# Earlier loads and weight turns, another order of TensorE's work in a beat, and residual sums on TensorE in the last stage

**Trace summary.** How to read it: one execution, slowest core, us unless ns; L and a number is a source line. 1 busy time by engine, 2 the same in 40 slices (tenths; PEclk the granted TensorE clock), 3 DMA queues, 4 the chain that set the end, 5 groups by cost and what they waited for, 6 DMA issues and landing times. The chain is left out here.

```text
span 769.2 us, 13209 instructions
## 1 busy us (share of the span) xinstructions
PE 584.5 (76%) x3718; PEld 311.0 (40%) x3718; DVE 494.9 (64%) x1327; ACT 446.7 (58%) x945; POOL 246.0 (32%) x454
## 2 busy tenths in 40 slices
PE   3167999997997997997899799798209998999600
PEld 2044333333332332333333233233109888888500
DVE  3068998985985985896897588571203444444387
ACT  4026888875874885795696586486104444445333
POOL 6010010223214124025033113114443655555554
PEclk9999999998998998999899899799658999999855
DMA  1594122023123123114012201000032222222183
GB/s 32 150 287 122 48 64 84 24 67 105 26 64 91 43 62 92 27 40 132 22 43 82 73 23 54 18 2 17 13 94 76 64 67 62 63 62 66 45 232 95
DMA packets 54215, 54.46 MB, mean 71 GB/s; under 512 B 8286, under 2 KB 37514, under 8 KB 54164
## 3 DMA queue, kind: packets, MB, share of 16 engines
q1 hardware_dynamic: 48372, 44.19, 20.5%
q0 software_dynamic: 4416, 8.53, 3.2%
q10 hardware_dynamic: 1376, 1.13, 0.5%
HBM read 29.01 MB, written 24.81 MB: 70 GB/s over the span
## 5 line engine op out<-in xcount | busy, mean ns | idle before, releaser
L642 DVE TENSOR_REDUCE mneg<-s_psum 128x1 f32<-128x512 f32 x512 | 325.7, 685 | 89.7 <-PE s_psum L809 50.1
L546 ACT ACTIVATE pt<-st_psum 128x512 f32<-128x512 f32 x512 | 279.7, 598 | 84.7 <-PE st_psum L825 78.6
L825 PE MATMUL st_psum<-qs,ks 64*128 64x512 f32 x512 | 200.3, 467 | 33.4 <-ACT pt L546 28.7
L809 PE MATMUL s_psum<-ks,qs 64*128 64x512 f32 x512 | 205.5, 475 | 25.6 <-DVE mneg L642 16.1
L895 PE MATMUL pv_psum<-pt,vst 128*16 128x512 f32 x1024 | 142.1, 630 | 0.0
L809 PEld LDWEIGHTS s_psum<-ks,qs 64*128 64x128 f32 x512 | 83.3, 193 | 141.0 <-DVE mneg L642 107.7
L825 PEld LDWEIGHTS st_psum<-qs,ks 64*128 64x128 f32 x512 | 81.3, 191 | 76.6 <-ACT pt L546 62.5
L1098 ACT ACTIVATE hid<-h_psum,b1c 128x256 f32<-128x256 f32 x144 | 57.1, 474 | 70.2 <-PE h_psum L1204 68.2
L1061 POOL DMA_INDIRECT results<-res,goal_now x72 | 71.6, 994 | 33.9 <-issue 33.9
L1211 PE MATMUL y_psum<-w2t,hid 128*128 128x128 f32 x576 | 73.3, 281 | 0.0
L1211 PEld LDWEIGHTS y_psum<-w2t,hid 128*128 128x128 f32 x576 | 69.1, 195 | 0.8 <-ACT hid L1098 0.2
(11 more groups left out here) (161 smaller groups left out, 688.6 us busy)
## 6 DMA issues: line engine op xcount, KB each, us to landing
parts<-high SPq DMA_DIRECT2D x32, 256.0 KB, 3.0
ks<-parts SPq DMA_DIRECT2D x128, 48.0 KB
qs<-parts SPq DMA_DIRECT2D x128, 48.0 KB
lot<-sent SPq DMA_DIRECT2D x37, 132.0 KB
parts<-low SPq DMA_DIRECT2D x16, 256.0 KB, 3.1
got<-results SPq DMA_DIRECT2D x16, 256.0 KB, 5.2
xres<-in_L_attn_x_dram SPq DMA_DIRECT2D x8, 256.0 KB, 6.7
pt<-in_L_ffn_W_dram SPq DMA_DIRECT2D x1, 2048.0 KB, 15.5
```

Of the source, the lines that this page charges most:

```text
L546: nc.scalar.activation(pt[:, n % PT_SLOTS, (g + 2) % 4, :], st_psum[:, k % ST_BANKS, :], ACT.Exp, scale=SCALE).then_inc(exp_done, 1)
L642: nc.vector.tensor_reduce(mneg[:, (n // 4) % 2, at:at + 1], s_psum[:, k % S_BANKS, :], AX_X, ALU.max, negate=True).then_inc(max_done, 1)
L809: mm(s_psum[:, k % S_BANKS, :], qs[rows, c, P * (n % 4):P * (n % 4) + P], ks[rows, c, g, :], start=True, stop=True).then_inc(s_made, 1)
L825: mm(st_psum[:, k % ST_BANKS, :], ks[rows, c, g, P * (n % 4):P * (n % 4) + P], qs[rows, c, :], start=True, stop=True).then_inc(st_made, 1)
```

**Timings so far.**

| what | us |
|---|---|
| median of three runs (lowest, highest) | 771.77 (769.48, 771.97) |
| the profiled execution, its own time | 771.83 |
| its span in the trace | 769.2 |
| TensorE busy | 584.5 (76%) |
| VectorE busy | 494.9 (64%) |
| ScalarE busy | 446.7 (58%) |
| TensorE busy between 20 and 40 us | 1.3 |
| TensorE busy between 200 and 300 us, at a granted clock of 0.93 | 88.3 |
| ScalarE's blanking of `ks` (line 594) | 3.7, from 6.75 to 10.45 |
| one copy of a turned piece of W1 on ScalarE (line 589) | 0.59 |
| sixteen transposes of weights (line 928), at 50.83 and at 66.31 | 3.66 and 1.99 |
| issue of W1's load, issue to landing (median of W1 and W2) | 40.04, 15.5 |
| last issue of the first quad's Q loads ends | 27.5 |

**Computes.**

```python
def _layernorm(x):                      # no scale or shift
    return (x - mean(x)) / sqrt(var(x) + 1e-5)

def attn(x):                            # (8, 512, 128), H = 16, hd = 8
    Q, K, V = proj(Wq, bq), proj(Wk, bk), proj(Wv, bv)
    attn = softmax(einsum('bhqd,bhkd->bhqk', Q, K) / sqrt(hd))
    return einsum('bhqk,bhkd->bhqd', attn, V) @ Wo.T + bo

def ffn(tgt):                           # E = 8, F = 512
    top_v, top_i = top_k(einsum('bsd,ed->bse', tgt, Wr) + br, 2)
    router_w = softmax(top_v) placed at the two chosen experts
    h = relu(einsum('bsd,efd->bsef', tgt, W1) + b1)
    o = einsum('bsef,edf->bsed', h, W2) + b2
    tgt2 = einsum('bsed,bse->bsd', o, router_w)
    return (tgt + tgt2 normalized) * gamma + beta

x = x + attn(_layernorm(x))
x = x + ffn(_layernorm(x))
```

**Patch.** The load of the second batch of x and those of W1 and W2 are issued at the start instead of after K and Q have come back. The sixteen pieces of W1 and W2 are turned two a beat in beats -8 to -1 instead of four a beat in beats 2 to 5. ScalarE blanks its two quads of `ks` after beat -10 instead of before the beats, and the bias columns are made in beat -9 instead of -12. In a beat TensorE makes all eight score matmuls, then the whole side task, then PV; before, the side task (the first half of it for V and O) stood after the fourth score matmul, and the second half after the eighth. ScalarE empties side tasks after its fourth exponential instead of its third. From the second batch on, Q's parts are stored two beats later. In the last stage TensorE sums the two results of each token in a bank of `h_psum` by two matmuls with the identity, and VectorE adds the residual to that bank in one operation instead of two.

```diff
@@ -118,7 +118,7 @@
 
 def expert_weights(T):
 
-    return range(4 * (T - 2), 4 * (T - 2) + 4) if 2 <= T < 6 else ()
+    return range(2 * (T + 8), 2 * (T + 8) + 2) if -8 <= T < 0 else ()
 
 
 def tiles(b, j=0, count=TILES):
@@ -306,11 +306,14 @@
             sp.dma_start(xres[:, 0:TILES, :], x_tiles[:, 0]).then_inc(x0_loaded, 16)
             for n, w in enumerate((Wk, Wq, Wv, Wo)):
                 sp.dma_start(wraw[:, n, :], w).then_inc(w_loaded, 16)
+            sp.dma_start(xres[:, TILES:2 * TILES, :], x_tiles[:, 1]).then_inc(x1_loaded, 16)
             for n, v in enumerate((bk, bq, bv)):
                 sp.dma_start(bcols[:, n:n + 1], v.rearrange("(d a) -> d a", a=1)).then_inc(b_loaded, 16)
             sp.dma_start(borow, bo.rearrange("(a d) -> a d", a=1)).then_inc(b_loaded, 16)
             sp.dma_start(wrraw, Wr).then_inc(b_loaded, 16)
             sp.dma_start(brrow[:], br.rearrange("(a d) -> a d", a=1)).then_inc(b_loaded, 16)
+            sp.dma_start(w1raw, W1.rearrange("e (c p) d -> p (e c) d", p=P)).then_inc(w1_loaded, 16)
+            sp.dma_start(w2raw, W2.rearrange("e p f -> p e f")).then_inc(w2_loaded, 16)
 
             def store_parts(w, b):
                 sp.wait_ge(side_done, SIDE["KQ"[w], b] + 1)
@@ -344,7 +347,7 @@
                         .then_inc(shift_in, 16)
                 if (b := once(T, -13)) is not None:
                     store_parts(0, b)
-                if (b := once(T, -10)) is not None:
+                if (b := once(T, -10 if T < 0 else -8)) is not None:
                     store_parts(1, b)
                 if (q := per_quad(T, -6)) is not None and q >= QUADS:
                     load_parts(q, 0)
@@ -355,9 +358,6 @@
                         load_parts(q, 1)
                         if q + 1 < QUADS:
                             load_parts(q + 1, 0)
-                    sp.dma_start(xres[:, TILES:2 * TILES, :], x_tiles[:, 1]).then_inc(x1_loaded, 16)
-                    sp.dma_start(w1raw, W1.rearrange("e (c p) d -> p (e c) d", p=P)).then_inc(w1_loaded, 16)
-                    sp.dma_start(w2raw, W2.rearrange("e p f -> p e f")).then_inc(w2_loaded, 16)
                     sp.dma_start(b1raw, b1.rearrange("e (c p) -> (e c) p", p=P)).then_inc(b1_loaded, 16)
                     for b in range(2, B):
                         sp.dma_start(xres[:, TILES * b:TILES * b + TILES, :], x_tiles[:, b]).then_inc(x_loaded, 16)
@@ -548,14 +548,9 @@
                     if g == 1 and (b := once(T, 34)) is not None:
                         act.wait_ge(gap_done, b + 1)
                         nc.scalar.activation(gexp[:], gap[:], ACT.Exp).then_inc(gexp_done, 1)
-                    if g == 2:
-                        for kind, of in early_tasks(T):
-                            if kind != "V":
-                                take_side(kind, of)
                     if g == 3:
                         for kind, of in early_tasks(T):
-                            if kind == "V":
-                                take_side(kind, of)
+                            take_side(kind, of)
 
                 if (b := once(T, -16)) is not None:
 
@@ -590,11 +585,12 @@
 
             act.wait_ge(b_loaded, 96)
             act.wait_ge(ident_ready, 1)
-            for c in range(2, QUADS):
-                nc.scalar.copy(ks[:, c], ident[:, SHIFT_ROW:P:32].unsqueeze(2).to_broadcast([P, 4, S]))\
-                    .then_inc(rows_blank, 1)
             for T in range(FIRST_BEAT, LAST_BEAT + 1):
                 beat(T)
+                if T == -10:
+                    for c in range(2, QUADS):
+                        nc.scalar.copy(ks[:, c], ident[:, SHIFT_ROW:P:32].unsqueeze(2).to_broadcast([P, 4, S]))\
+                            .then_inc(rows_blank, 1)
             store_tails(act, 1)
             kept.count_turns("scalar", act, table_ready)
 
@@ -694,7 +690,7 @@
                 maxima(T, 3)
                 for kind, of in early_tasks(T):
                     take_early(kind, of)
-                if T == -12:
+                if T == -9:
                     take_columns()
                 if (b := once(T, -18)) is not None and b > 0:
                     if b == 1:
@@ -830,13 +826,6 @@
                 src, w = (xt[:, of % 2], 2) if kind == "V" else (ot[:], 3)
                 return mm(side_psum[:, 0, P * j:P * j + P], src[:, P * j:P * j + P], wt[:, w, :], start=True, stop=True)
 
-            def second_half(kind, of):
-
-                if kind in ("V", "O"):
-                    for j in range(2, TILES):
-                        ins = tokens_of(kind, of, j)
-                    ins.then_inc(side_made, 1)
-
             def side(kind, of):
                 i = SIDE[kind, of]
                 bank = side_psum[:, 0, :]
@@ -856,9 +845,8 @@
                 elif kind in ("K", "Q"):
                     ins = mm(bank, wt[:, "KQ".index(kind), :], xt[:, of % 2], start=True, stop=True)
                 elif kind in ("V", "O"):
-                    for j in range(2):
-                        tokens_of(kind, of, j)
-                    return
+                    for j in range(TILES):
+                        ins = tokens_of(kind, of, j)
                 elif kind == "OT":
                     for j in range(TILES):
                         ins = nc.tensor.transpose(bank[:, P * j:P * j + P], onorm[:, j, :], ident[:])
@@ -901,18 +889,16 @@
                 scores_t(T, 0)
                 scores(T, 1)
                 scores_t(T, 1)
-                for kind, of in early_tasks(T):
-                    side(kind, of)
                 scores_t(T, 2)
                 scores(T, 2)
                 scores_t(T, 3)
                 scores(T, 3)
                 for kind, of in early_tasks(T):
-                    second_half(kind, of)
+                    side(kind, of)
                 values(T)
                 for kind, of in late_tasks(T):
                     side(kind, of)
-                if T == -12:
+                if T == -9:
                     columns()
 
                 for n in expert_weights(T):
@@ -1150,11 +1136,10 @@
 
 
             def combine(b):
-                dve.wait_ge(got_in[b], 32)
+                dve.wait_ge(z1_done, b + 1)
                 at = tiles(b)
-                nc.vector.tensor_tensor(z1[:, b % 2], got[:, 0, at, :], kept.xn2[:, at, :], ALU.add).then_inc(z1_done, 1)
-                dve.wait_ge(z1_done, b + 1)
-                nc.vector.tensor_tensor(z[:, b], z1[:, b % 2], got[:, 1, at, :], ALU.add).then_inc(z_done, 1)
+                nc.vector.tensor_tensor(z[:, b], h_psum[:, b % FC, :].rearrange("p (j d) -> p j d", d=D),
+                                        kept.xn2[:, at, :], ALU.add).then_inc(z_done, 1)
                 dve.wait_ge(z_done, b + 1)
                 for j in range(TILES):
                     ins = nc.vector.bn_stats(stats3[:, b, j, :], z[:, b, j, :])
@@ -1212,6 +1197,14 @@
                                      start=(f == 0), stop=(f == FC - 1))
                         ins.then_inc(y_made, 1)
 
+            for b in range(B):
+                pe.wait_ge(got_in[b], 32)
+                if b >= FC:
+                    pe.wait_ge(z_done, b - FC + 1)
+                both = [got[:, k, tiles(b), :].rearrange("p j d -> p (j d)") for k in range(2)]
+                mm(h_psum[:, b % FC, :], ident[:], both[0], start=True, stop=False)
+                mm(h_psum[:, b % FC, :], ident[:], both[1], start=False, stop=True).then_inc(z1_done, 1)
+
 
 # ---- launch: one core; inputs and outputs as the reference has them ----
 _INS = ["L0_attn_x", "L0_attn_Wq", "L0_attn_bq", "L0_attn_Wk", "L0_attn_bk", "L0_attn_Wv", "L0_attn_bv",
```

**Forecast.** TensorE, 88% busy, was taken as the bound in the middle, with VectorE's wait at the start and its chain at the end. The sum was 771.8 - 17 - 5 - 1, about 749 us, range 737 to 761.

**After the run.** The edit saved 1.5% of the run time.

The changed kernel takes 761.6 us (median of ten runs, 755.33 to 763.76), the kernel before 772.07 us beside it (ten runs, 769.48 to 775.27): a ratio of 0.9852, with a 95% interval of 0.9824 to 0.9880. By that ratio it is faster by about 11.4 us (by the medians 10.5), and it lies just above the predicted range of 737 to 761. The profiled execution took 761.85 us, with a span of 760.1.

What follows compares the result with a forecast made beforehand.

Steps and rivals of the forecast that it cites:

- the start: Before beat 6: early loads and weight turns let beat 0 begin near 35 us and beat 6 near 52, 17 us gained.
- the sum: Whole kernel: 771.8 - 17 - 5 - 1, about 749 us.
- Nothing later takes them back: After beat 6: the 17 us gained by then stay gained to the end.
- The middle: Beats bound by TensorE: waits for side work shrink, the first exponential's wait loses its filler, net gain 5 us.
- one wait that would shrink: TensorE before line 868, in the middle: the 13.2 us wait should halve.
- the growing wait: TensorE's wait for the first exponential, already 28.7 us: the side task no longer fills it; growth not sized separately.
- its rival: Fourth transposed score matmul exposes 0.2 us more per beat, 26 us; last-stage sums cost 9; 790 us, slower at 0.05.
- is the bound, 88% busy: In the middle TensorE limits the time, 88% busy, and the order changes no matmul.
- The last stage: VectorE's end chain loses eight additions, 5.2 us; the first sum's two float32 matmuls return 3.5 to 4; net gain 1.

**Why the prediction was right about the start and wrong about the sum.**

The main cause of the measured outcome: the early loads and weight turns bring the first transposed scores 17.4 us forward, and the new order of a beat gives about 8 us of it back. With the order alone put back the kernel takes 0.9749 of the time before instead of 0.9852 (7.9 us of 767.53). The order alone in the kernel before makes it 14.2 us slower; 3.2 of these are there before the first transposed scores, where there is no exponential to wait for.

- **The start, forecast as 17 us gained: right.** The first transposed scores come at 51.73 instead of 69.15 us. VectorE's wait of 20.7 us for the second batch of x is gone, and the weights are turned while K and Q are on their way. That the total came so near is in part luck: beat 0 was forecast near 35 us and began at 33.53, and the six beats from there to the first transposed scores were forecast at 16.4 us and took 18.2.
- **"Nothing later takes them back": wrong.** The lead is 15.3 us at beat 12. TensorE ran at its lower clock (0.50) from 37.0 to about 57.5 us, so that beat 6 and most of beat 7 were worked at half speed (a score matmul took 0.79 us instead of 0.49), while the kernel before had the full clock in all of its beats from 6 on. The low clock is there in all four kernels that were run with the early start, and the later it ended the smaller was the lead at beat 12: at 57.5, 58.3, 61.8 and 64.5 us, with leads of 15.3, 14.4, 13.9 and 12.8. The first and the third of these are the changed kernel and one that differs from it in the last stage only. That the clock is the whole of the 2.1 us was not tested.
- **The middle, forecast as 5 us gained: wrong, and this is the step that failed.** In place of a gain of 5 us there was a loss of about 8, which is nearly all of the 12.6 us between the forecast of 749 and the measured 761.6. The forecast took one wait that would shrink (13.2 us before the transposes of normalized rows, measured 7.4) and set it above one that would grow. It did name the growing wait: the fourth transposed score matmul has to have the bank that the first exponential is still reading, and the side task no longer fills that time. But it put this at less than the gain and gave the full price, 26 us, only to its rival. Measured, the wait for exponentials there rose from 28.7 to 62.2 us, 33.5 more. Not all of that lengthens the kernel, since other waits went. A regular stretch of four beats, which comes back with the same length in every batch, costs 0.25 or 0.92 us more. The eighteen stretches that repeat to 0.04 us between beats 12 and 132 take 231.4 us before, 241.8 in the changed kernel, and 231.4 with the old order put back: 10.4 us, all of it the order's. (At beat 132 the kernel with the old order put back is 7.9 us ahead of the changed one, since it had come to beat 12 2.5 us later, with its longer low clock.) Over all thirty stretches the lead shrank from 15.3 to 8.35 us, and with the old order put back it grew from 12.8 to 16.3; these are single executions, and the twelve irregular stretches alone add up to 205.1 and to 199.7 us in two kernels with the same beats. Moving the whole side task ahead of that wait and leaving all else as changed gave 0.9693, 12.2 us better than the change, with the wait at 23.0 us and the eighteen regular stretches at 227.4. That isolates the unfilled wait as the order's cost.
- **TensorE "is the bound, 88% busy": a reading that misled.** The engine did the same matmuls in either order, and the order still moved the time by 8 to 14 us. What counts in a beat is the chain of its matmuls and the waits that nothing fills. The Trainium skill, "Perfetto Trace Analysis", section Identifying the Most-Contended Engine, warns that the busy share of matmuls is a poor measure of how near the limit one is; this case agrees: with TensorE busy for 88.3 of 100 us in the kernel before, the regular stretches of 13.45 and 12.94 us still came down to 13.14 and 12.70 with the same matmuls, when the whole side task stood before the wait.
- **The last stage, forecast as 1 us gained: the sign right, the gain larger (2.3).** The first sum took 3.5 us of TensorE (2.07 and 1.46) and not 4.16, since the clock rose within it (0.53 from 728 to 730 us, 1.00 from there on); the other seven sums held VectorE up no further, and the eight additions that fell away had taken 5.7 us and not 5.2. From landing to end it takes 30.1 instead of 32.4 us. With the sums alone put back on VectorE it is 32.5 us, and the kernel is 4.7 us slower by the ratios.
- **The sum** in the traces: 17.4 gained at the start, 2.1 lost by beat 12, 7.0 lost by beat 132 (10.4 in the regular stretches, less 3.4 gained in the others), 1.5 lost from there to the landing of the results, 2.3 gained at the end, together 9.1, the difference of the spans. These are one trace of each kernel; the terms of the middle would shift by some us with another pair.

What stays open: once in a batch, four beats around the scatter of the rows take 15 to 22 us instead of 13 to 14, in every kernel, with ScalarE and VectorE both released late by something that the profile doesn't name. These stretches differ between kernels by up to 5 us each. Part of the gain of the best kernel over the old order lies there; no run took them apart. Nor was any run made with only the early loads and turns, or without the later stores of Q's parts, so what these are worth alone is read from the traces and not measured.

**What to carry to other kernels.**

When matmuls rotate through fewer banks than a loop body needs, the place just ahead of the matmul that comes round is worth as much as the work that can be put there: leave independent work in that place, and move it only from one such wait to another. When weighing a new order on an engine that works in sequence, price every wait that loses its filler at the time of the filler, in every turn, before counting the waits that shrink. A load that an early statistic waits for can hold a whole pipeline; that gain can be read from a timeline, here to within half a microsecond, with two errors of 1.5 to 2 us that offset each other. When two kernels' traces are compared, look first for stretches that repeat to the hundredth: they show the price of an order, while a lead at one place also carries what differs from one execution to the next.

**What the runs showed of the hardware.**

TensorE's clock can fall while the engine is nearly always at work. Windows of the changed kernel (busy time of each engine, then the granted clock, the share of the transfers and GB/s):

```profile
30.00:38.00 8.00, 7.00 (x37) 4.44 (x37) 5.61 (x16) 5.53 (x12) 2.83 (x5) 0.94 0.35 96
38.00:46.00 8.00, 7.64 (x16) 3.27 (x17) 5.81 (x10) 0.82 (x2) 0.00 (x0) 0.50 0.63 181
46.00:54.00 8.00, 6.96 (x18) 3.06 (x16) 7.39 (x12) 2.15 (x5) 0.00 (x0) 0.50 0.63 177
54.00:58.00 4.00, 3.95 (x11) 1.44 (x9) 2.00 (x4) 2.52 (x6) 0.00 (x0) 0.57 0.00 0
58.00:66.00 8.00, 7.29 (x48) 3.46 (x48) 7.07 (x13) 5.73 (x13) 0.00 (x0) 1.00 0.21 61
```

Before it fell from 1.00 (2.4 GHz) to 0.50 (1.2 GHz), the engine had done dense transposes, three score matmuls at once, and then single ones paced by VectorE's maxima (nine in 5.58 us, the last of them after the fall):

```profile
29.99 3.61 PE L914 MATMUL st_psum<-ident,pt 128*128 128x128 f32 x28 [0.22 <-DVE w1l L709]
...
34.81 5.58 PE L805 MATMUL s_psum<-ks,qs 64*128 64x512 f32 x9 [0.55 <-DVE mneg L638]
```

The fall came at 37.0 us: the clock is 0.99 from 36 to 37 and 0.50 from 37 to 38. From 30 to 37 us the engine was busy for 6.1 of 7 us, and no wait in the timeline of the stretch was over 0.6 us. It came back to 1.00 at about 57.5 us, in a stretch of score matmuls and a projection with the engine busy for 3.95 of 4 us. The Trainium skill, "TensorE: Matmul & The Clock Gate", Part 1, lays the lower clock to an idle engine and the full one to a busy one; by the busy times here the engine was not idle, so this stretch does not fit that reading. What the chip counts as work was not tested.

The column of the granted clock also reads 1.00 at the very start, where it can't be taken at its word: a float32 matmul of 512 columns took 2.08 us at 17.55 us, under a listed clock of 1.00, and the same at 43.66 us took 2.07 under 0.50. The duration of a known matmul is the better witness there. By that witness the clock had risen at about 26 us, in the middle of a run of nothing but transposes of the weights, from 22.23 to 33.53 us: one took 0.42 us up to there and 0.27 from there on, and the last 28 took 3.61 us.
